# Attention over 6404 keys in one kernel: value products in 25 larger parts instead of 52 half bursts, scores placed head by head

### Which function is being tuned?

```python
Q = (query @ w_q.T).reshape(b, sq, 16, 8).transpose(0, 2, 1, 3)      # sq = 1024
K = (key @ w_k.T).reshape(b, sk, 16, 8).transpose(0, 2, 1, 3)        # sk = 6404
V = (value @ w_v.T).reshape(b, sk, 16, 8).transpose(0, 2, 1, 3)
scores = einsum('bhqd,bhkd->bhqk', Q, K) / sqrt(8) + alibi_bias
attn = softmax(scores, axis=-1)
ctx = einsum('bhqk,bhkd->bqhd', attn, V).reshape(b, sq, 128)
x = x + ctx @ w_o.T + b_o
...
x = x + experts(layernorm(x))      # 64 experts, the best three for each token
```

### What was edited?

The second pass is now laid out in cycles of four key tiles (13 a unit). The columns of a unit's 26 bursts, 512 of each, are cut into 25 parts of about 532 columns, at multiples of four; a part that crosses from one burst to the next is issued in two pieces. A cycle has two places for a part, so one of the 26 places of a unit stays empty. Parts run three places behind the scores of their unit. Scores are issued head by head in the order `TURN`, and ScalarE follows that order; one step of the first pass stands between the scores of the first tile's two heads, one behind them, and the other two follow the scores of the third tile. The waits of ScalarE, of GpSimd and of the loads of keys are counted in the new parts and turns.

```diff
@@ -38,10 +38,16 @@
 SLOTS = 52
 EXPS = 2 * KT
 BURSTS = (KT + 1) // 2
-HALVES = 2 * BURSTS
+CYCLES = SLOTS // 4
+PLACES = 2
+PARTS = PLACES * CYCLES - 1
+PART_LAG = 3
 PRING = 5
 SBANKS = 3
-FOLD_AT = 8
+FOLD_CYCLE = 2
 CW = 512
 NCHUNK = (SKP + CW - 1) // CW
...
@@ -81,13 +87,29 @@
+TURN = ((0, 0), (0, 1), (1, 1), (1, 0), (2, 0), (2, 1), (3, 0), (3, 1))
+ORDER = [(4 * c + k, h) for c in range(CYCLES) for k, h in TURN if 4 * c + k < KT]
+TURN_OF = {kh: n for n, kh in enumerate(ORDER)}
+def exps_upto(kt):
+    return 1 + max(TURN_OF[k, h] for k in range(kt) for h in range(2))
+COPY_AFTER = 2, 0
+FOLD_TURN = TURN_OF[4 * FOLD_CYCLE, 1] + 1
 def ring_base(u):
-    return 1 + (2 * KT + 1) * min(u, 1) + (2 * KT + 2) * max(u - 1, 0)
+    return 1 + (EXPS + 1) * min(u, 1) + (EXPS + 2) * max(u - 1, 0)
 def ring_score(u, kt, h):
-    return ring_base(u) + 2 * kt + h + (1 if u and kt > FOLD_AT else 0)
+    n = TURN_OF[kt, h]
+    return ring_base(u) + n + (1 if u and n >= FOLD_TURN else 0)
 def ring_maxima(u):
...
@@ -95,17 +117,28 @@
 def ring_sums(u):
-    return ring_base(u + 1) + (2 * (FOLD_AT + 1) if u < NU - 1 else -1)
+    return ring_base(u + 1) + (FOLD_TURN if u < NU - 1 else -1)
 RING = {}
 for _u in range(NU):
     RING[ring_maxima(_u)] = "maxima", _u
     RING[ring_sums(_u)] = "sums", _u
-    for _kt in range(KT):
-        for _h in range(2):
-            RING[ring_score(_u, _kt, _h)] = "score", _u * EXPS + 2 * _kt + _h
+    for _kt, _h in ORDER:
+        RING[ring_score(_u, _kt, _h)] = "score", _u * EXPS + TURN_OF[_kt, _h]
 assert sorted(RING) == list(range(len(RING)))
+def part(n):
+    edges = [round(i * BURSTS * QH / PARTS / 4) * 4 for i in (n, n + 1)]
+    cuts = [edges[0]] + [b * QH for b in range(BURSTS) if edges[0] < b * QH < edges[1]] + [edges[1]]
+    return [(x // QH, x % QH, x % QH + y - x) for x, y in zip(cuts, cuts[1:])]
+def parts_upto(b):
+    return 1 + max(n for n in range(PARTS) for c, _, _ in part(n) if c <= b)
 def constants():
...
@@ -469,23 +502,23 @@
                     act.activation(values[:, k0 * D:k1 * D], bank(4 + g % 3, (k1 - k0) * D), ACT.Copy).then_inc(s_v_done, 1)
                 act.activation(warm[:], eps_t[:], ACT.Exp)
-                def exps(u, kt):
-                    n = u * BURSTS + kt // 2
-                    if kt % 2 == 0:
+                def exp(u, kt, h):
+                    n, e = u * BURSTS + kt // 2, u * EXPS + TURN_OF[kt, h]
+                    if TURN_OF[kt, h] == min(TURN_OF[k, i] for k in range(kt // 2 * 2, min(kt // 2 * 2 + 2, KT))
+                                             for i in range(2)):
                         if n >= PRING:
-                            act.wait_ge(s_pv, 2 * (n - PRING + 1))
+                            before, b = divmod(n - PRING, BURSTS)
+                            act.wait_ge(s_pv, before * PARTS + parts_upto(b))
                         elif n == 0:
                             act.wait_ge(s_kst, 64)
                             for i in range(len(K0_PIECES)):
                                 act.wait_ge(s_k0[i], 128)
-                    for h in range(2):
-                        e = u * EXPS + 2 * kt + h
-                        act.wait_ge(s_s, e + 1)
-                        act.activation(p_slot(u, kt, h), bank(4 + ring_score(u, kt, h) % SBANKS), ACT.Exp).then_inc(s_exp, 1)
+                    act.wait_ge(s_s, e + 1)
+                    act.activation(p_slot(u, kt, h), bank(4 + ring_score(u, kt, h) % SBANKS), ACT.Exp).then_inc(s_exp, 1)
                 def copy_sums(u):
-                    act.wait_ge(s_pv, (u + 1) * HALVES)
+                    act.wait_ge(s_pv, (u + 1) * PARTS)
                     if u:
                         act.wait_ge(s_folded, u)
                     act.activation(acc_copy[:], bank(7), ACT.Copy).then_inc(s_acc, 1)
...
@@ -499,9 +532,9 @@
                 for u in range(NU):
                     max_rows(u)
-                    for kt in range(KT):
-                        exps(u, kt)
-                        if kt == 4 and u:
+                    for kt, h in ORDER:
+                        exp(u, kt, h)
+                        if u and (kt, h) == COPY_AFTER:
                             copy_sums(u - 1)
                 copy_sums(NU - 1)
...
@@ -691,28 +724,26 @@
                         m = pe.transpose(bank(b, P, t * P), max_cols[:, t * P:(t + 1) * P], ident[:])
                     m.then_inc(s_mT, 1)
-                def scores(u, kt):
-                    if kt == 0:
+                def score(u, kt, h):
+                    if (kt, h) == ORDER[0]:
                         pe.wait_ge(s_mrow, 2 * (u + 1))
-                    for h in range(2):
-                        r = slice(h * HALF, (h + 1) * HALF)
-                        pe.matmul(bank(ring_bank(ring_score(u, kt, h))), keys[u % 2][r, kt * P:(kt + 1) * P],
-                                  queries[u % 3][r, :], start=True, stop=True).then_inc(s_s, 1)
+                    r = slice(h * HALF, (h + 1) * HALF)
+                    pe.matmul(bank(ring_bank(ring_score(u, kt, h))), keys[u % 2][r, kt * P:(kt + 1) * P],
+                              queries[u % 3][r, :], start=True, stop=True).then_inc(s_s, 1)
                 def pv(u, n):
-                    b, half = divmod(n, 2)
-                    kts = range(2 * b, min(2 * b + 2, KT))
-                    q = slice(half * (QH // 2), (half + 1) * (QH // 2))
-                    pe.wait_ge(s_exp, u * EXPS + 2 * (kts[-1] + 1))
                     if n == 0:
                         pe.wait_ge(s_vst, u + 1)
                         if u:
                             pe.wait_ge(s_acc, u)
-                    for kt in kts:
-                        for h in range(2):
-                            g = (kt % 2) * 2 + h
-                            m = pe.matmul(bank(7)[g * 32:(g + 1) * 32, q], staged[:, u % 2, kt, h, :],
-                                          p_slot(u, kt, h)[:, q], start=(n == 0), stop=(half == 1 and kt >= KT - 2))
+                    for b, q0, q1 in part(n):
+                        pe.wait_ge(s_exp, u * EXPS + exps_upto(min(2 * b + 2, KT)))
+                        for kt in range(2 * b, min(2 * b + 2, KT)):
+                            for h in range(2):
+                                g = (kt % 2) * 2 + h
+                                m = pe.matmul(bank(7)[g * 32:(g + 1) * 32, q0:q1], staged[:, u % 2, kt, h, :],
+                                              p_slot(u, kt, h)[:, q0:q1], start=(n == 0 and b == 0),
+                                              stop=(kt >= KT - 2 and q1 == QH))
                     m.then_inc(s_pv, 1)
                 def fold_sums(u):
...
@@ -725,29 +756,47 @@
                                       start=True, stop=True)
                     m.then_inc(s_folded, 1)
-                def b_slot(u, j):
-                    if u and j < 6:
-                        pv(u - 1, HALVES - 6 + j)
-                    elif u < NU and j >= 6:
-                        pv(u, j - 6)
-                    if u < NU and j < KT:
-                        scores(u, j)
-                    if u and j == FOLD_AT:
-                        fold_sums(u - 1)
-                for g in range((NU + 1) * SLOTS + SHIFT + FOLD_AT + 1):
-                    u, i = divmod(g, SLOTS)
-                    if g >= SLOTS + SHIFT:
-                        b_slot(*divmod(g - SLOTS - SHIFT, SLOTS))
+                def pv_place(u, x):
+                    if u >= 0 and x >= PART_LAG and u < NU:
+                        pv(u, x - PART_LAG)
+                    elif u > 0 and x < PART_LAG - 1:
+                        pv(u - 1, PLACES * CYCLES + x - PART_LAG)
+                def s_place(u, kt, h):
+                    if 0 <= u < NU and kt < KT:
+                        score(u, kt, h)
+                def a_place(u, i):
                     if u < NU:
                         a_step(u, i)
-                    if u and i == 2 and u <= NU:
-                        max_transpose(u - 1)
                     if u == 0:
                         if FIRST_K + i < NCHUNK:
                             project_k(FIRST_K + i)
                         for k in v_tiles(i):
                             project_v(k)
+                for g in range((NU + 1) * CYCLES + 1 + FOLD_CYCLE + 1):
+                    u, c = divmod(g, CYCLES)
+                    v, d = divmod(g - CYCLES - 1, CYCLES)
+                    pv_place(v, PLACES * d)
+                    s_place(v, 4 * d, 0)
+                    a_place(u, 4 * c)
+                    s_place(v, 4 * d, 1)
+                    if v > 0 and d == FOLD_CYCLE:
+                        fold_sums(v - 1)
+                    a_place(u, 4 * c + 1)
+                    s_place(v, 4 * d + 1, 1)
+                    s_place(v, 4 * d + 1, 0)
+                    pv_place(v, PLACES * d + 1)
+                    s_place(v, 4 * d + 2, 0)
+                    s_place(v, 4 * d + 2, 1)
+                    a_place(u, 4 * c + 2)
```

(11 more changed lines are left out.)

### Where does the old version spend its time?

The page is one execution under the profiler, slowest core; times in us unless marked ns, Lnnn a source line. Parts: engine busy times, 40 slices in busy tenths (PEclk is TensorE's granted clock), DMA queues, the critical chain, the costliest instruction groups (busy, mean ns, idle before and its releaser), DMA issues. The chain is left out here.

```text
span 1372.2 us, 26538 instructions
## 1 busy us (share of the span) xinstructions
PE 1257.6 (92%) x11035; PEld 529.4 (39%) x11036; DVE 1097.6 (80%) x1171; ACT 976.3 (71%) x1789; POOL 100.4 (7%) x102
## 2 busy tenths in 40 slices
PE   3698999999999999999999999999999999733995
PEld 1255433333333333333333333333333334321553
DVE  7578999999999999999999999999999960251444
ACT  1112888888888888888888888888888889611432
POOL 5020000000000000000000000000000000024332
PEclk9655999999999999999999999999999999955998
DMA  5275015000010101000000000000000000331982
GB/s 164 47 280 138 32 46 158 35 26 34 22 36 20 40 19 40 20 36 24 33 27 29 28 29 28 31 25 35 22 37 23 11 2 1 109 121 47 352 307 71
DMA packets 39376, 88.60 MB, mean 65 GB/s; under 512 B 4450, under 2 KB 14358, under 8 KB 37344
## 3 DMA queue, kind: packets, MB, share of 16 engines
q1 hardware_dynamic: 35976, 79.92, 16.8%
q0 software_dynamic: 3280, 6.99, 2.0%
HBM read 70.28 MB, written 17.03 MB: 64 GB/s over the span
## 5 line engine op out<-in xcount | busy, mean ns | idle before, releaser
L553 DVE TENSOR_REDUCE chunk_max<-psum 128x2 f32<-128x988 f32 x832 | 981.7, 1186 | 84.0 <-PE psum L681 57.4
L485 ACT ACTIVATE probs<-psum 128x512 f32<-128x512 f32 x1632 | 883.4, 596 | 142.9 <-PE psum L699 117.2
L714 PE MATMUL psum<-probs,vstage 128*32 128x256 f32 x6528 | 530.3, 391 | 5.5 <-POOL vstage L452 4.9
L699 PE MATMUL psum<-queries,keys 64*128 64x512 f32 x1632 | 423.7, 498 | 2.9 <-ACT queries L497 1.8
L681 PE MATMUL psum<-keys,queries 64*128 64x494 f32 x1664 | 353.9, 412 | 17.5 <-DMA queries<-qc_d 14.3
L699 PEld LDWEIGHTS psum<-queries,keys 64*128 64x128 f32 x1632 | 165.7, 184 | 341.2 <-ACT probs L485 299.3
L714 PEld LDWEIGHTS psum<-probs,vstage 128*32 128x32 f32 x6528 | 131.8, 108 | 286.9 <-ACT probs L485 265.3
L681 PEld LDWEIGHTS psum<-keys,queries 64*128 64x128 f32 x1664 | 170.5, 193 | 44.8 <-issue 19.6
L452 POOL COPY vstage<-values 128x816 f32<-128x816 f32 x16 | 14.9, 935 | 948.9 <-PE psum L714 923.9
L923 ACT ACTIVATE vstage<-psum 128x512 f32<-128x512 f32 x32 | 19.1, 597 | 77.8 <-PE psum L1116 77.8
L1029 DVE TENSOR_TENSOR vstage<-psum,b_t 128x512 f32<-128x512 f32 x32 | 22.1, 692 | 44.5 <-PE psum L1126 44.5
(11 more groups left out here) (125 smaller groups left out, 399.6 us busy)
## 6 DMA issues: line engine op xcount, KB each, us to landing
w_late<-in_w SPq DMA_DIRECT2D x34, 512.0 KB, 6.9
w_pre<-in_w SPq DMA_DIRECT2D x30, 512.0 KB, 7.4
keys<-k_d SPq DMA_DIRECT2D x60, 128.0 KB
keys<-k_d SPq DMA_DIRECT2D x60, 120.0 KB
keys<-k_d SPq DMA_DIRECT2D x60, 96.0 KB
k_d<-probs SPq DMA_DIRECT2D x2, 2048.0 KB, 11.6
keys<-k_d SPq DMA_DIRECT2D x60, 64.0 KB
k_d<-vstage SPq DMA_DIRECT2D x2, 1216.0 KB, 13.3
```

The costliest lines, as they stand in the source:

```text
L485: act.activation(p_slot(u, kt, h), bank(4 + ring_score(u, kt, h) % SBANKS), ACT.Exp).then_inc(s_exp, 1)
L553: dve.tensor_reduce(chunk_max[:, o:o + 2], src[:, :, 0:AW], AX.X, ALU.max).then_inc(s_a_free, 1)
L699: pe.matmul(bank(ring_bank(ring_score(u, kt, h))), keys[u % 2][r, kt * P:(kt + 1) * P], queries[u % 3][r, :], start=True, stop=True).then_ ...
L714: m = pe.matmul(bank(7)[g * 32:(g + 1) * 32, q], staged[:, u % 2, kt, h, :], p_slot(u, kt, h)[:, q], start=(n == 0), stop=(half == 1 and k ...
```

### How fast was the old version?

| what | value |
|---|---|
| time, median of 3 runs | 1374.11 us (1370.78 to 1374.93) |
| the profiled execution | 1373.99 us, span 1372.2 us |
| TensorE matmul, busy | 1257.6 us, 92% |
| VectorE, busy | 1097.6 us, 80% |
| ScalarE, busy | 976.3 us, 71% |
| TensorE, VectorE, ScalarE busy from 300 to 1000 us | 695.29, 659.78, 603.42 us of 700 |

### What was expected?

The prediction took TensorE to set the pace and VectorE to bound the gain, 36 us inside units and 30 us at their changes. It expected 15 us and 7 us of these: 1374 - 22 = 1352 us, range 1328 to 1384.

### What happened to the run time?

The edit cost 7.6% of the run time.

The changed kernel takes 1477.7 us (median of 4 runs, 1470.56 to 1486.99) against 1373.17 us of the kernel before in the same comparison (1370.78 to 1374.93): 1.076 times as long, 95% interval 1.070 to 1.083. The profiled execution has a span of 1468.7 us against 1372.2 us, 96.5 us more.

The account below looks back on a forecast made before the run.

Parts of the forecast that it names:

- the wait on which the sum rested: Inside units, each cycle's fourth first-pass step waits until VectorE frees its banks; about 2.36 us against 2.37 us just fits.
- TensorE sets the pace without a wait: In 15 of 16 units: TensorE takes 0.33 + 0.32 + 0.57 = 1.22 us between two pairs of scores, without a wait.
- Fewer entries into value products save about 0.1 us each: Value products: two entries a cycle instead of four save about 0.2 us a cycle, some given back to short pieces.
- The tight chain: After VectorE frees banks: two scores, a part, a score and a step, about 2.36 us against 2.37 us stocked by VectorE.
- which has three score banks and little slack, would add to it: ScalarE, inside the units: would add to the loss if the kernel got slower; no size given.
- The bound of 36 us inside the units: Inside fifteen units, VectorE bounds the gain: (1.232 - 1.186) x 52 x 15 = 36 us; about half, 15 us, expected.
- The way to a slower kernel: Inside units: parts of 1.15 us or more, chain 0.1 us late each cycle, near 1386 us; slower by over 0.3%: 0.25.
- The changes of unit give back about 7 us: At changes of unit: the empty place shortens TensorE's queue, about 7 us of VectorE's 30 us of waits in fifteen.

### Why was the prediction wrong?

It forecast 1352 us (1328 to 1384) and gave "faster" a chance of 0.62; the kernel takes 1477.7 us. The mechanism was wrong and not only the size: a wait that the sum left without a price makes the loss, and the wait on which the sum rested is hardly there.

**The main cause.** Scores have three PSUM banks, so a score can't start before the exponential of the third score ahead of it has ended: 0.59 us from a score to its exponential, 0.60 us for the exponential, 0.05 us to the next score, 1.24 us together. Before, this loop closed within about one slot of 1.23 us (two scores, one step of the first pass, half a burst of value products): it runs from the first score of a pair to the second of the next, and the value products stood inside the waiting time. The change puts four scores in a row and a whole part of value products, 1.04 us, behind them. The wait comes first and the part after it: 1.24 + 0.43 (from the fourth score to the part) + 1.04 = 2.71 us for a half cycle, two key tiles for both heads, which took 2.46 us in two slots. With two banks more for the scores the kernel, with half the matmuls of the first pass left out in both cases, took 1343.7 us in place of 1497.8 us; 118 us of the difference lie in the fifteen units before the last; 40 us lie in the last unit, where the slower run also had a granted clock of 0.50 for 60 us, so they are not the loop alone. With each exponential 0.22 us shorter the half cycle fell by 0.23 us, to 2.48 us. With nothing but two half bursts of value products put together in the kernel before, that kernel took 1512.9 us for 1374.5 us.

How tight the loop was before, three rows of that kernel show (start us, us, engine line op, count, idle before); one load of weights lasts 0.18 us:

```profile
701.08 0.18 PEld L699 LDWEIGHTS psum<-queries,keys 64*128 64x128 f32 x2 [0.41 <-ACT probs L485]
...
701.68 2.25 ACT L485 ACTIVATE probs<-psum 128x512 f32<-128x512 f32 x4 [0.21 <-PE psum L699]
...
702.31 0.20 PEld L699 LDWEIGHTS psum<-queries,keys 64*128 64x128 f32 x2 [0.41 <-ACT probs L485]
```

The second load of the later pair starts 0.02 us behind the first, at 702.33. That is 1.24 us after the pair ahead of it, and 0.05 us after the first exponential of that pair has ended (701.68 + 0.60). A slot takes 1.2314 us on the mean, so the loop had no slack. Whether it held the kernel before back by a little was not separated.

**Step by step.**

- "TensorE sets the pace without a wait", by three stretches of 0.33, 0.32 and 0.57 us between two pairs of scores: true of the first score of each pair, and incomplete. The second score of a pair stood at the end of the bank loop, which had no slack, and hence the order could not be coarsened.
- Fewer entries into value products save about 0.1 us each, 0.2 us a cycle of four key tiles: right, though the estimate named no row. A part takes 1.03 to 1.04 us for 2 x 0.57 = 1.14 us, 0.2 us for two parts.
- The tight chain is the one of VectorE's banks: a step of the first pass waits until VectorE has read the two PSUM banks that it is to fill, and scores, a part and a step behind it take about 2.36 us against the 2.37 us that VectorE has in stock. This is the step that failed. VectorE held up the changed kernel for 2.1 of 700 us (300 to 1000 us); it waited 0.42 us for TensorE in each half cycle. The chain is real, but it comes behind the bank loop: it shows where that loop was made shorter. With five score banks a step waited for VectorE and half cycles of 2.14 and 2.64 us alternate; with the parts made half as large a step waited 0.27 us in every second half cycle.
- ScalarE, "which has three score banks and little slack, would add to it": the right suspect, but no time was put on it. The trace of before allowed a sum: a score starts at 701.09 and its exponential at 701.68, 0.59 us; with 0.60 us for the exponential, 0.32 us to the value products and 1.05 us for a part a half cycle lasts at least 2.56 us, and 15 x 26 x (2.56 - 2.46) = 39 us are lost. This was worked out only afterwards, and still falls short: the way from a score straight to the part takes 0.43 us and from bank to score 0.05 us.
- The bound of 36 us inside the units took VectorE to need 1.186 us a step. That was wrong too: when the next step is ready it starts a reduction every 1.11 us ((4.50 - 1.18) / 3, from four in 4.50 us of the changed kernel). Nothing of the result hangs on it.
- The way to a slower kernel, VectorE's chain 0.1 us late in every cycle and 1386 us, was mis-sized in its own sum: it took 0.06 us a cycle (4.98 for 4.92), 12 us, where 0.1 us in 15 x 13 cycles is 19.5 us. The loss is 105 us, so neither comes near it.
- The changes of unit give back about 7 us, through the one place for a part that stays empty: mis-sized. A unit cost 66.08 - 52 x 1.2314 = 2.0 us beyond its slots before; an undisturbed one costs 71.0 - 26 x 2.71 = 0.5 us now, 22 us in fifteen. What part of it is the empty place wasn't separated. About 10 us of it are lost again, most of them in seven of the fifteen units, which last 72.1 to 72.5 us in place of 71.0; in all seven the granted clock of the unit is 0.98 for 1.00.

With the parts made half as large and the new order of scores kept, the kernel took 1433.7 us. There, in every second half cycle, the loop closes between the third score of one group and the second of the next, 1.18 us, with two steps and half a part behind it, 2.65 us. So what counts is everything that stands in program order between a score that has just been let go and the next one that must wait, wherever that is.

### What carries over to other kernels?

Before work is grouped into larger blocks, write down for each ring of n buffers the loop: from an item's issue through the other engine to the issue of the n-th item behind it, plus whatever stands in program order until the ring is entered again; compare it with the period, for every item and not for the last alone. A chain that nearly fits isn't the limit before all the other rings have been put through the same sum. An engine with idle time can still set the pace through the length of one of its instructions. A small saving for each block (0.1 us here) needs a ring deep enough to cover the longer block, and where PSUM is full, as here with four banks for the steps, three for the scores and one for the sums, that ring can't be had.

### What did the runs show of the hardware?

The granted clock fell behind the waits at some changes of unit. Windows of the changed kernel at two changes of unit, and then of the kernel before (from:to, length, then busy time and instructions of PE, PEld, DVE, ACT and POOL, granted clock, share of DMA, GB/s; all but the last three in us):

```profile
350.00:354.00 4.00, 3.44 (x20) 1.60 (x20) 3.68 (x4) 3.86 (x9) 0.56 (x1) 0.98 0.19 72
354.00:358.00 4.00, 4.00 (x28) 2.01 (x24) 2.05 (x3) 2.23 (x5) 0.00 (x0) 0.59 0.14 54
...
420.00:424.00 4.00, 3.39 (x23) 1.28 (x22) 3.57 (x4) 3.35 (x8) 0.87 (x1) 1.00 0.18 67
424.00:428.00 4.00, 4.00 (x31) 2.00 (x31) 3.34 (x4) 3.36 (x8) 0.00 (x0) 1.00 0.13 55
```

```profile
338.00:342.00 4.00, 3.65 (x36) 1.35 (x36) 3.48 (x3) 3.60 (x8) 0.87 (x1) 1.00 0.13 54
342.00:346.00 4.00, 4.00 (x41) 2.04 (x40) 2.65 (x5) 2.48 (x6) 0.00 (x0) 1.00 0.11 42
```

Matmuls were busy for 3.44 of 4 us at the first change and for 3.39 us at the second, and only the first is followed by a clock of 0.59, so the busy time of these 4 us alone does not tell which change is followed by a lower clock. In the kernel before they were busy for 3.65 us, and the clock stayed at 1.00 from 150 to 1190 us. A granted clock of 0.50 is 1.2 GHz and 1.00 is 2.4 GHz. Such a stretch costs a unit 1.2 us, and 8.9 us where it lasted over 20 us (in the run with one matmul for two in each step of the first pass and three score banks). The waits of 0.48 us inside a unit did not lower it: between the changes it is 1.00 in every window that was read. The Trainium skill says in TensorE: Matmul & The Clock Gate, section "A second HAM failure mode: psum-queue depth-cycling", that short idle gaps between groups of matmuls that cycle through PSUM banks can make the clock swing. By that rule the inside of the units could suffer; while the units run, these traces show a lower clock only behind changes of unit and in the last unit. Why one unit escapes and another doesn't stays open. The spread of the changed kernel's times goes with it: the two shorter executions (1470.56 and 1472.59 us) had a mean granted clock of 0.925 and 0.926, the two longer (1482.82 and 1486.99 us) 0.913 and 0.914.

Instructions on VectorE and on ScalarE overlap in their rows when the next one's input is ready. Four exponentials of 0.60 us take 2.07 us, one each 0.49 us, and reductions of 1.18 us start every 1.11 us. So the mean duration of an instruction overstates what these two engines need for several in a row.
